# A conditioned transformer block: modulation on transposed rows, division on transposed context, masks in row tiles

**Trace summary.** The page is one execution under the profiler, slowest core; times in us unless marked ns, Lnnn a source line. Parts: engine busy times, 40 slices in busy tenths (PEclk is TensorE's granted clock), DMA queues, the critical chain, the costliest instruction groups (busy, mean ns, idle before and its releaser), DMA issues. The chain is left out here.

```text
span 399.2 us, 13080 instructions
## 1 busy us (share of the span) xinstructions
PE 336.4 (84%) x4042; PEld 258.4 (65%) x4042; DVE 286.9 (72%) x738; ACT 215.9 (54%) x511; POOL 269.5 (68%) x633
## 2 busy tenths in 40 slices
PE   4256888888889799888888888988777999999996
PEld 0043456656666566656666556665556999999996
DVE  3566778887888878888888888888953645454542
ACT  3112756665667566665657656665645544433442
POOL 3265787776777777776777767764476677777760
PEclk9998899999999999999999999999988999999999
DMA  6650111111121013121121112101220555545542
GB/s 178 173 136 1 25 26 40 33 26 26 33 34 24 23 26 39 26 23 24 29 36 26 23 23 36 32 10 12 44 42 17 106 110 107 100 104 105 108 89 46
DMA packets 30745, 21.19 MB, mean 53 GB/s; under 512 B 4479, under 2 KB 30401, under 8 KB 30722
## 3 DMA queue, kind: packets, MB, share of 16 engines
q1 hardware_dynamic: 30722, 20.91, 27.1%
HBM read 18.16 MB, written 2.47 MB: 52 GB/s over the span
## 5 line engine op out<-in xcount | busy, mean ns | idle before, releaser
L699 DVE TENSOR_REDUCE mx<-bank 128x4 f32<-128x512 f32 x128 | 82.0, 681 | 24.0 <-PE bank L969 23.8
L540 ACT ACTIVATE P<-bank 128x512 f32<-128x512 f32 x128 | 73.5, 601 | 40.6 <-PE bank L996 40.6
L409 POOL TENSOR_SCALAR_AFFINE_SELECT P<-P 128x512 f32<-128x512 f32 x128 | 78.5, 635 | 10.7 <-ACT P L540 9.1
L603 ACT ACTIVATE hT<-bank,b1c 128x256 f32<-128x256 f32 (+1 forms) x80 | 36.7, 474 | 49.2 <-PE bank L1119 49.0
L364 POOL TENSOR_TENSOR ts<-tn,bcm 128x144 f32<-128x144 f32 x64 | 31.9, 499 | 43.8 <-DMA bcm<-modulation 40.4
L1012 PE MATMUL bank<-P,vx 128*10 128x128 f32 x1024 | 35.2, 277 | 21.0 <-DVE gated L749 19.6
L943 PE MATMUL bank<-identb,stack 128*128 128x128 bf16 x512 | 41.1, 225 | 11.1 <-POOL stack L400 9.5
L397 POOL TENSOR_SCALAR stack<-resid 128x288 bf16<-128x288 f32 x32 | 14.6, 456 | 47.3 <-DVE resid L690 47.3
L724 DVE COPY qkT<-bank 128x1024 bf16<-128x1024 bf16 x64 | 43.4, 678 | 3.2 <-PE bank L943 3.2
L549 ACT COPY ctxT<-bank 128x512 f32<-128x512 f32 x32 | 18.7, 585 | 48.7 <-PE bank L1012 45.5
L943 PEld LDWEIGHTS bank<-identb,stack 128*128 128x128 bf16 x512 | 31.5, 101 | 18.4 <-POOL stack L400 17.0
(11 more groups left out here) (120 smaller groups left out, 837.0 us busy)
## 6 DMA issues: line engine op xcount, KB each, us to landing
bcm<-modulation SPq DMA_DIRECT2D x64, 144.0 KB, 3.4
bcg<-modulation SPq DMA_DIRECT2D x64, 72.0 KB, 3.1
xr<-in_x SPq DMA_DIRECT2D x4, 576.0 KB, 5.7
out<-xr SPq DMA_DIRECT2D x16, 144.0 KB, 2.7
qkT<-mT SPq DMA_DIRECT2D x128, 2.0 KB
w<-in_L_cond_W SPq DMA_DIRECT2D x2, 288.0 KB
wa_a<-in_L_cond_Wa SPq DMA_DIRECT2D x1, 432.0 KB
modulation<-mod SPq DMA_DIRECT2D x2, 54.0 KB, 2.4
```

The lines of the kernel that those rows point to most:

```text
L409: g.affine_select(out=part, in_=part, compare_op=ALU.is_ge, fill=0.0, base=0, pattern=[[0, HH // 2], [1, 128]], channel_multiplier=-1).the ...
L540: a.activation(P[h][:, n * HH // 2:(n + 1) * HH // 2, :], bank[ST_BANK[n]][:, :].rearrange("p (h t) -> p h t", t=128), ACT.Exp, scale=SCAL ...
L603: a.activation(hT[q][0:n, c, :], bank[H_BANK[c]][0:n, 0:256], ACT.Silu, bias=b1c[0:n, c:c + 1]).then_inc(s["silu_done"], 1)
L699: v.tensor_reduce(mx[:, h, n * HH // 2:(n + 1) * HH // 2], bank[k][:, :].rearrange("p (h t) -> p h t", t=128), AX.X, ALU.max)\
```

**Starting point.**

- time, median of 3: 397.79 us
- profiled execution, its own time: 400.97 us
- its span: 399.2 us
- mean granted TensorE clock: 0.983
- TensorE matmul busy: 336.4 us (84%)
- VectorE busy: 286.9 us (72%)
- GpSimd busy: 269.5 us (68%)
- ScalarE busy: 215.9 us (54%)

**Reference program.**

```python
mod = silu(c) @ Wa + ba
sh_msa, sc_msa, g_msa, sh_mlp, sc_mlp, g_mlp = split(mod, 6, axis=1)
x = x + g_msa * attn(ln(x) * (1 + sc_msa) + sh_msa)     # per sequence
x = x + g_mlp * mlp(ln(x) * (1 + sc_mlp) + sh_mlp)

def attn(x):   # 16 heads of 9 features, 128 tokens
    q, k, v = heads(x @ Wq), heads(x @ Wk), heads(x @ Wv)
    w = softmax(causal(q @ k.T / sqrt(9)))
    return merge(w @ v) @ Wp + bp
def mlp(x):
    return silu(x @ W1 + b1) @ W2 + b2   # 144 -> 576 -> 144
def ln(x):
    return (x - mean(x)) * rsqrt(var(x) + 1e-6)
```

**Modification.**

- The normalized rows are transposed before modulation: two transposes, with the last 16 features repeated once by GpSimd. The scale is then one value per partition, and ScalarE makes the high part while evacuating, VectorE the low part. The shift becomes product rows: shift times weights for all sequences is computed once and laid into rows 64 to 127 of the rest weights; a selection column picks the sequence's row. The broadcasts of scale and shift through DRAM are gone.
- Two heads share 32 context rows, so the context is 256 columns wide. One matmul spreads the sums over their rows, VectorE divides the transposed context, and the projection takes it as it is; the transposes to tokens and back are gone.
- Each mask product of 128 rows and 512 columns becomes two of 64 rows and 256 columns, alternating between the two banks and the two halves of the rows.
- GpSimd takes the split of the maxima and the residual additions from VectorE, and the inverse root becomes a power on GpSimd with one correction on VectorE.
- Context evacuation, residuals and statistics move to other places in the engines' orders, and the x loads are grouped 4, 8, 10, 10.

```diff
+CS = 16
+DEN = HD
+TAIL = 64
+SHIFT_HI, SHIFT_LO = 64, 96
+GROUPS = (0, 4, 12, 22, 32)
+NEARLY = 24
...
+            for n in range(8):
+                sp.dma_start(wp[n * CS:n * CS + HD, :, :],
+                             Wp.rearrange("(h r) c -> r h c", h=2)[n * HD:(n + 1) * HD, :, :]).then_inc(s["wp_in"], 16)
+            sp.dma_start(wp[DEN:DEN + 1, 0, :], bp.unsqueeze(0)).then_inc(s["wp_in"], 16)
...
+            g.affine_select(out=mask[:, :, :], in_=mask[:, :, :], compare_op=ALU.is_ge, fill=MASKED, base=0,
+                            pattern=[[-64, 2], [1, 128]], channel_multiplier=-1)
+            g.affine_select(out=mask_up[:, :, :], in_=mask_up[:, :, :], compare_op=ALU.is_ge, fill=MASKED, base=64,
+                            pattern=[[-64, 2], [1, 128]], channel_multiplier=-1)
+            g.affine_select(out=spread[:, :].rearrange("p (a c) -> p a c", c=CS),
+                            in_=spread[:, :].rearrange("p (a c) -> p a c", c=CS), compare_op=ALU.not_equal, fill=1.0,
+                            base=-DEN, pattern=[[-CS, 8], [0, CS]], channel_multiplier=1)
+            for u in range(4):
+                last = g.memset(view(vx[u], DEN, [[64, HH], [32 + CS, 2]]), 1.0)
+            last.then_inc(s["consts"], 1)
...
+            def guess_inverse_root(times, lo, hi):
+                pool.wait_ge(s["var_ready"], times)
+                g.tensor_tensor(guess[:, lo:hi], var[:, lo:hi], power[:, lo:hi], ALU.pow).then_inc(s["guessed"], 1)
+            def repeat_tail(b, p, ready, repeated):
+                pool.wait_ge(s[ready], b + 1)
+                standing()
+                g.tensor_copy(tn[p][:, D:D + 2 * KB].rearrange("p (r c) -> p r c", c=KB),
+                              tn[p][:, KA:D].unsqueeze(1).to_broadcast([128, 2, KB])).then_inc(s[repeated], 1)
+            def repeat1(i, u):
+                repeat_tail(4 * i + u, u % 2, "t_ready", "t_repeated")
...
+            def maxima_parts(i, u, h):
+                b, p = 4 * i + u, u % 2
+                pool.wait_ge(s["max_done"], 4 * b + 2 * h + 2)
+                if due(2 * b + h - 1):
+                    pool.wait_ge(s["mT_done"], 2 * b + h - 1)
+                m = mx[:, h, :].rearrange("p (n c) -> p n c", n=2)
+                standing()
+                g.tensor_copy(mm_part(h, 0), m).then_inc(s["mhi"], 1)
+                pool.wait_ge(s["mhi"], 2 * b + h + 1)
+                g.tensor_tensor(mm_part(h, 1), m, mm_part(h, 0), ALU.subtract).then_inc(s["mm_ready"], 1)
+            def add_attention(i, u):
+                b, p = 4 * i + u, u % 2
+                pool.wait_ge(s["gated_read"], b + 1)
+                row = xr[:, bass.ds(b, 1), :]
+                g.tensor_tensor(row, row, gated[p][:, :].unsqueeze(1), ALU.add).then_inc(s["x1_ready"], 1)
...
             def step(i, u, behind, more):
                 if more >= 1:
                     split(*later(i, u, 1))
-                if behind == 0:
-                    split_w1()
                 if behind >= 1:
                     select(*later(i, u, -1), 0, 0)
                     select(*later(i, u, -1), 0, 1)
-                if more >= 4:
-                    modulate1(*later(i, u, 4))
-                if more == 0:
-                    modulate2(0, 0)
+                if more >= 0:
+                    maxima_parts(i, u, 0)
+                if behind >= 3:
+                    add_attention(*later(i, u, -3))
                 if behind >= 1:
                     select(*later(i, u, -1), 1, 0)
                     select(*later(i, u, -1), 1, 1)
+                if behind == 0:
+                    split_w1()
+                if isinstance(i, int) and i == 0 and u == 2:
+                    guess_inverse_root(3, GROUPS[2], NB)
+                if more == 3:
+                    guess_inverse_root(4, 0, NEARLY)
+                if more >= 0:
+                    maxima_parts(i, u, 1)
                 if more >= 4:
-                    split1(*later(i, u, 4))
-                if more == 0:
-                    modulate2(0, 1)
+                    repeat1(*later(i, u, 4))
+                if more == 1:
+                    repeat2(0)
                 if more < 0:
-                    modulate2(1, 0)
-                    modulate2(1, 1)
-            def modulate2(j, t):
+                    repeat2(1)
...
+            def add_mlp(j, t):
                 b = 2 * j + t
-                scale_and_shift(b, t, "t2_ready", f"bc2_in{t}", 16 * j + 16, "scaled2", "ym2_ready")
-                split_y(b, t, "ym2_ready", "yhi2_ready", "y2_ready", "xT2_done", b - 1)
-            sequences(pool, step)
-            with pool.Fori(2, NPAIR) as j:
-                modulate2(j, 0)
-                modulate2(j, 1)
+                pool.wait_ge(s["gated2_ready"], b + 1)
+                row = xr[:, bass.ds(b, 1), :]
+                g.tensor_tensor(row, row, gated2[t][:, :].unsqueeze(1), ALU.add).then_inc(s["result_ready"], 1)
+            def pair(j):
+                repeat2(j + 2)
+                add_mlp(j, 0)
+                add_mlp(j, 1)
...
+            def scaled_high(b, p, half, src, n, done, free, ready):
+                act.wait_ge(s[done], b + 1)
+                if due(free[1]):
+                    act.wait_ge(s[free[0]], free[1])
+                one = bass.ds(b, 1)
+                cols = slice(half * 128, half * 128 + 128)
+                a.activation(zh[p][:, cols], src[:, 0:128], ACT.Identity, scale=scaleT[n][:, 0, one])
+                a.activation(zrest[p][:, cols], src[:, 128:256], ACT.Identity, bias=chosen[:, one],
+                             scale=scaleT[n][:, 1, one]).then_inc(s[ready], 1)
+            def scale_y(i, u):
+                b, p = 4 * i + u, u % 2
+                scaled_high(b, p, 0, bank[B_XT], 0, "xT_done", ("qkv_done", b - 1), "zhi_ready")
...
             def step(i, u, behind, more):
-                if more == 1:
-                    deviation(3, 0, NEARLY)
-                if behind >= 2:
-                    evacuate_ctx(*later(i, u, -2))
                 if behind >= 1:
                     exponentials(*later(i, u, -1), 0, 0)
                     exponentials(*later(i, u, -1), 0, 1)
                 if more >= 3:
-                    evacuate_y(*later(i, u, 3))
+                    scale_y(*later(i, u, 3))
+                if more >= 2:
+                    evacuate_qkv(*later(i, u, 2))
+                if more < 0:
+                    scale_y2(0, 0)
+                if behind >= 1:
+                    exponentials(*later(i, u, -1), 1, 0)
+                    exponentials(*later(i, u, -1), 1, 1)
+                if more >= 0:
+                    evacuate_mT(i, u, 0)
                 if more >= 4:
                     normalize1(*later(i, u, 4))
                 if behind >= 1:
-                    exponentials(*later(i, u, -1), 1, 0)
-                if behind >= 2:
-                    evacuate_back(*later(i, u, -2))
-                if behind >= 1:
-                    exponentials(*later(i, u, -1), 1, 1)
-                if more >= 0:
-                    evacuate_mT(i, u, 0)
-                if more >= 2:
-                    evacuate_qkv(*later(i, u, 2))
+                    evacuate_ctx(*later(i, u, -1))
                 if more >= 0:
                     evacuate_mT(i, u, 1)
+            def scale_y2(j, q):
+                if isinstance(j, int) and j == 0:
+                    act.wait_ge(s["scale_ev1"], 1)
+                for t in range(2):
+                    b = 2 * j + t
+                    free = ("qkv_done", NB) if isinstance(j, int) and j < 2 else ("w1_done", FC * j - FC)
+                    scaled_high(b, q, t, bank[t], 1, "xT2_done", free, "zhi2_ready")
...
+            def scaled_low(b, p, half, src, n, high, ready):
+                dve.wait_ge(s[high], b + 1)
+                one = bass.ds(b, 1)
+                cols = slice(half * 128, half * 128 + 128)
+                v.scalar_tensor_tensor(out=zl[p][:, cols], in0=src[:, 0:128], scalar=scaleT[n][:, 0, one],
+                                       in1=zh[p][:, cols].bitcast(F32), op0=ALU.mult, op1=ALU.subtract)
+                v.scalar_tensor_tensor(out=zrest[p][0:KB, cols], in0=src[0:KB, 128:256],
+                                       scalar=scaleT[n][0:KB, 1, one], in1=zrest[p][0:KB, cols].bitcast(F32),
+                                       op0=ALU.mult, op1=ALU.subtract).then_inc(s[ready], 1)
+            def scale_y(i, u):
+                scaled_low(4 * i + u, u % 2, 0, bank[B_XT], 0, "zhi_ready", "yT_ready")
...
             def invert_sums(i, u):
                 b, p = 4 * i + u, u % 2
-                tok = bank[B_CTX][:, :].rearrange("p (h c) -> p h c", c=32)
-                dve.wait_ge(s["tok_done"], b + 1)
-                v.reciprocal(rden[:, :], tok[:, :, HD]).then_inc(s["rden_ready"], 1)
+                dve.wait_ge(s["den_done"], b + 1)
+                v.reciprocal(rden[:, :], bank[B_CTX][:, 256:512]).then_inc(s["rden_ready"], 1)
```

(176 more changed lines are left out.)

530 lines of the change are left out of this document (254 added, 276 removed).

**Estimate beforehand.** TensorE and VectorE were taken as near their limit in the attention loop, TensorE as the limit in the MLP. 397.8 - 24 (loop) - 3.5 (MLP) - 4 (handover) - 2 (opening) = 364 us, range 349 to 382.

**After the run.** Run time went up by 15.8%.

The kernel after takes 460.94 us, the median of 4 runs (459.97 to 464.04), against 398.03 us before: a ratio of 1.158, 95% interval 1.154 to 1.162. The forecast was 364 us. The profiled execution has a span of 458.3 us and a mean granted TensorE clock of 0.885, where it was 399.2 us and 0.983.

The account below looks back on a forecast made before the run.

Parts of the forecast that it names:

- the size of the wider division: Attention loop, VectorE: two scaled subtractions and the wider division add an estimated 0.85 us a sequence; its sum goes 7.6 to 6.5.
- 0.75 us a sequence from the rest of the loop: Attention loop: after dependencies keep part of the saved engine work, 0.75 us less a sequence, 24 us over 32.
- The starting point, 8.34 us: Attention loop before the change: one sequence takes about 8.34 us, read from the ctxn transpose at 159.86 and 168.20.
- the handover to the MLP: Between attention and MLP: broadcast wait of 3.88 us and about 2.5 us on GpSimd go, new scaling takes some back: 4 us.
- TensorE's work: Attention loop: back transposes, one input transpose and about half of two mask pairs go, 0.9 us less a sequence.
- The mask products of 64 rows: Attention loop, TensorE: 64-row halves running side by side save about half of two mask pairs of 0.6 us, near 0.4.
- The MLP stage: TensorE is the limit, about 5.5 us a pair; two transposes of 0.11 less in 16 pairs give 3.5 us.
- The opening: Start of the kernel: the modulation's round trip goes, weight products and copies are added; 2 us less.
- The other side: Attention loop: maxima split waits behind GpSimd's selections, each sequence grows 0.5 us, ending at 404 us; chance of slower 0.05.

**Why the prediction was wrong.**

**The cause of the measured outcome.** The reciprocal of the softmax sums is what makes this kernel slow: 460.9 us where 364 were forecast and the kernel before took 398.0. With the division moved to the transposed context, VectorE inverts 256 columns instead of 16, and this takes 1.735 us a sequence instead of 0.245. With a copy of the same 256 columns in its place (0.40 us, the inversion left out) the kernel took 401.5 us instead of 460.9.

Of these 59.5 us, two parts can be told apart.
- The operation itself: 1.33 us longer than the copy, in 32 sequences 43 us at most. It lies on the loop: TensorE sits in its fixed order at the projection, for up to 1.8 us a sequence, until the context is divided, and VectorE's later work, the second maxima, the key evacuation and the gate, stands behind it. At full clock a sequence took 9.18 us with the reciprocal and 7.8 with the copy. With useless matmuls put into TensorE's waits in both kernels, which kept the clock up, the two took 437.9 and 399.1 us: 38.8 us for the operation.
- The clock: behind that wait and the next one, 1.2 us for the gated product, the granted clock falls in most sequences from 1.00 to 0.50, that is from 2.4 to 1.2 GHz, and the 32 matmuls that weigh v with the softmax weights take 1.94 us instead of 1.08, with the masks and scores behind them slowed too, while VectorE has nothing to do. With useless matmuls in the two waits and the reciprocal left alone, the clock was 1.00 from 100 to 300 us and the kernel took 437.9 us: 23 us of the loss were the clock. (38.8 and 23.1 are 2.4 more than the 59.5, because filling the waits gains the kernel with the copy 2.4 us too.) The Trainium skill, "TensorE: Matmul & The Clock Gate", section "HAM oscillation — how this bites in real kernels", describes a loop whose waits bring the lower clock back each time round. Its example has longer waits, for DMA; this trace agrees in the pattern, with 0.83 as the mean from 100 to 300 us, and has it with waits of 1.7 and 1.2 us between engines.

**The step that failed first: the size of the wider division.** The forecast gave VectorE 0.85 us of new work a sequence, "from its rows of like size", for the two scaled subtractions and the wider division, and took its sum of operations from 7.6 to 6.5 us. Measured, the subtractions take 0.35 and 0.33 us, the reciprocal 1.735 and the multiplication 0.425: 2.84 us, where the old reciprocal and multiplication took 0.54, so 2.30 more. VectorE's sum rose to 8.0 us. With a copy (0.40 us) for the reciprocal the new work would be 0.96 us, near the forecast: the missing term is the reciprocal's 256 columns.

Its slope could have been read before the run. The reciprocal of the sums had one row, 245 ns for 16 columns, but the layer norm of the kernel before holds reciprocals of two other lengths in the same trace (columns: line, operation, shapes, count, busy us, mean ns):

```profile
L660 DVE RECIPROCAL rsd<-sd 128x28 f32<-128x28 f32 x1 | 0.3, 309 | 0.0
L660 DVE RECIPROCAL rsd<-sd 128x4 f32<-128x4 f32 x1 | 0.2, 168 | 0.0
```

That is 5.9 ns a column, and as an estimate from these two rows 168 + 252 x 5.9 = 1650 ns for 256 columns. The runs measured 0.245 us for 16 columns, 0.935 for 128 and 1.735 for 256, so 6.2 ns a column; the copy of 256 columns, its fixed part included, comes to 1.6 ns a column. The Trainium skill, "VectorE: DVE Perf Modes", section "First, the fixed hardware budget", says that the reciprocal is an iterative divide with a repeat count of 8, which a reader could have taken as a warning; it gives no time for it, and the slope measured here is 6.2 ns. In the token layout the sums were 16 columns wide, and spread in transposed context they are 256, each sum inverted for 16 rows.

**The second step: 0.75 us a sequence from the rest of the loop.** The forecast took 0.9 us of work from TensorE and 1.1 from VectorE and counted on 0.75 us less a sequence. With the copy for the reciprocal the usual sequence takes 7.8 us, and the kernel before took 8.15 there. So the rest of the change gives 0.33 us, not 0.75. Two things were wrong. The starting point, 8.34 us, was read from one pair of instructions, and the mean is 8.15. And work was summed by engine, though the loop is a chain over two of them: VectorE from the first maxima to the gated product, then TensorE from the weighing to the next scores, where VectorE idles. The residual addition (0.31 us) and the residual of q and k (0.45 us) were in that idle time before the change, where VectorE, from 60 to 260 us, still waited 18.9 us in 25 waits for the next scores. By that wait, to take the first out gains nothing (no run tests it alone), and the second was moved to a place ahead of the gated product. With the copy and this one operation put back behind the gated product, the kernel took 391.7 us instead of 401.5.

**A cost that the forecast did not name: the power on GpSimd.** The inverse root of the variance, a power operation, takes 4.18 us for 24 columns there, and GpSimd's order sets it ahead of its split of the score maxima into two bfloat16 parts. The chain that ended last in the kernel after (start us, us, what):

```profile
327.87 4.17 POOL guess L364
332.04 0.14 POOL mm L415
...
332.27 0.21 POOL mm L417
...
332.53 0.29 PE bank L1067
```

TensorE's whole order stands behind the maxima there. The interval with this power in it is 14.1 us, and one near the opening, with 3.53 us for 20 columns, is also 14.1; with the copy in place of the reciprocal these two are 13.7 and 13.3 us among others of 7.8, 11 us more together. That is about as much as 0.33 us in each of 31 sequences brings (10 us), so by the traces the power, with the few falls of the clock that are left, is why the kernel with the copy is no faster than the one before. A third one stands in the handover to the MLP (1.66 us on the chain), and of the 4 us forecast there 0.8 came. No run puts the power back, so what it costs is read from the traces alone.

**What held.** TensorE's work fell as forecast: busy for 7.10 us a sequence before and 6.23 with the copy and the residual moved, both at a clock of 1.00 from 100 to 200 us, so 0.87 us less where 0.9 was forecast. The mask products of 64 rows gain what was forecast: a pair takes 0.39 us from start to end, where it took 0.59. The MLP stage lost 3.4 us from the second pair's matmuls with W2 to the end, the usual pair going from 5.51 to 5.29 us; 3.5 were forecast, from two transposes of 0.11 us less in each of 16 pairs. The new scaling on ScalarE and VectorE runs there while TensorE does the 20 matmuls with W2 (2.6 us) and what follows them. The opening, forecast at 2 us less, is 0.4 us longer.

**The other side.** The way to a slower kernel that the forecast named, the split of the maxima coming late behind GpSimd's selections (0.5 us a sequence, 404 us), did not happen in the steady loop: the two parts take 189 and 202 ns, and TensorE waited for them only where they stood behind the power, 3.9 and 4.8 us. The slower outcome had another mechanism, which the forecast did not name. A wide reciprocal alone was enough for most of it: one of 240 columns added to the kernel before, in the old order of work, made 398.9 us into 436.3, with the clock still at 1.00. The loss of clock showed in most sequences only in the new order.

What stays open: why the clock holds at 1.00 in the old order with TensorE busy for 78% of the time and falls in the new one at 75%, part of it at half clock. The traces show that the new order has two waits of up to 1.8 and 1.2 us with 1.2 us of work between them, and that the old order with the wide reciprocal has 1.05 and 0.68 us. Whether the sums could be inverted more cheaply before they are spread, no run tested.

**What to carry to other kernels.**

Before moving an operation to another layout, count its columns there, and price it by rows of the same operation: one short row does not separate the fixed part from the slope, so look in the whole trace for a second length, also in another stage (here 4 and 28 columns in the layer norm). An operation that is cheap at 16 columns may be the longest of the loop at 256. Where two engines hand a loop back and forth, price a change by the chain of one round, from the trace of several rounds; work that filled an idle stretch is worth nothing when it is removed, and costs time when it is put ahead of the hand-over (0.2 us of the 0.45 here). A longer wait of TensorE can cost its own length and then, at half clock, the length of the work behind it once more.

**What the runs showed of the hardware.**

- VectorE's reciprocal in float32 from PSUM: 0.245 us for 16 columns, 0.935 for 128, 1.645 for 240, 1.735 for 256; from SBUF 0.168 for 4 and 0.309 for 28. A copy of the same 256 columns takes 0.401 us.
- GpSimd's power: 1.65 us for 8 columns, 3.53 for 20, 4.18 for 24. A multiplication of 144 columns took 0.49 us there.
- Useless matmuls in TensorE's waits made the kernel 23 us faster; the granted clock in the loop went from 0.83 to 1.00.
- The split of the maxima, two operations of 8 columns, takes 189 and 202 ns on GpSimd, where VectorE took 336 and 492.
